# A stage of its own for the rotated attention: earlier keys and values, two output banks, another order of steps

**Trace summary.** How to read it: one execution, slowest core, us unless ns; L and a number is a source line. 1 busy time by engine, 2 the same in 40 slices (tenths; PEclk the granted TensorE clock), 3 DMA queues, 4 the chain that set the end, 5 groups by cost and what they waited for, 6 DMA issues and landing times. The chain is left out here.

```text
span 2588.3 us, 34763 instructions
## 1 busy us (share of the span) xinstructions
PE 2420.4 (94%) x11760; PEld 1959.3 (76%) x11760; DVE 1185.5 (46%) x2010; ACT 916.3 (35%) x2407; POOL 889.2 (34%) x673
## 2 busy tenths in 40 slices
PE   7999999999999889999999998669999999998999
PEld 5888888888888778877777776547777777776787
DVE  6322323223222434444344355757666666666322
ACT  5443344333443321124344352534333343333000
POOL 2323132231322087732232131125443444433432
PEclk9999999999999989999999999679999999999999
DMA  4112021110200032300000001121011110000111
GB/s 142 53 33 61 8 69 32 36 57 12 69 23 30 19 127 97 97 20 27 22 21 18 15 0 37 34 63 38 24 32 32 36 36 28 29 24 25 49 45 45
DMA packets 55904, 107.98 MB, mean 42 GB/s; under 512 B 7600, under 2 KB 12208, under 8 KB 55728
## 3 DMA queue, kind: packets, MB, share of 16 engines
q1 hardware_dynamic: 50384, 91.86, 11.8%
q0 software_dynamic: 3024, 11.01, 1.2%
q10 hardware_dynamic: 2448, 4.52, 0.5%
HBM read 105.27 MB, written 2.10 MB: 41 GB/s over the span
## 5 line engine op out<-in xcount | busy, mean ns | idle before, releaser
L64 PE MATMUL ps<-l_wo_hi,l_heads_hi 128*128 128x512 f32 (+1 forms) x640 | 259.9, 406 | 26.6 <-DVE all_x L800 16.7
L64 PE MATMUL ps<-all_xn_hi,l_wq_hi 128*128 128x512 f32 (+1 forms) x640 | 258.8, 404 | 0.0
L67 PE MATMUL ps<-all_xn_hi,l_wq_lo 128*128 128x512 f32 (+1 forms) x640 | 252.4, 394 | 0.0
L68 PE MATMUL ps<-all_xn_lo,l_wq_hi 128*128 128x512 f32 (+1 forms) x640 | 252.3, 394 | 0.0
L68 PE MATMUL ps<-l_wo_lo,l_heads_hi 128*128 128x512 f32 (+1 forms) x640 | 250.5, 391 | 0.0
L67 PE MATMUL ps<-l_wo_hi,l_heads_lo 128*128 128x512 f32 (+1 forms) x640 | 250.0, 391 | 0.0
L462 POOL TENSOR_TENSOR l_probs<-l_probs,l_recip 128x512 f32<-128x512 f32 (+1 forms) x96 | 127.3, 1326 | 312.2 <-DVE l_recip L778 312.2
L1690 POOL TENSOR_TENSOR l_probs<-l_probs,l_recip 128x512 f32<-128x512 f32 x64 | 66.7, 1042 | 484.4 <-DVE l_recip L1972 484.2
L64 PEld LDWEIGHTS ps<-l_wo_hi,l_heads_hi 128*128 128x128 f32 (+1 forms) x640 | 120.2, 188 | 66.4 <-issue 29.0
L64 PE MATMUL ps<-all_ctx_hi,l_wk_hi 128*128 128x512 f32 (+1 forms) x352 | 145.2, 412 | 8.5 <-POOL l_wk_lo L445 8.5
L1962 DVE TENSOR_TENSOR l_probs<-ps,l_bias 128x512 f32<-128x512 f32 x64 | 44.2, 691 | 220.2 <-PE ps L1762 220.1
(11 more groups left out here) (330 smaller groups left out, 5965.2 us busy)
## 6 DMA issues: line engine op xcount, KB each, us to landing
l_stage<-in_l_wq SPq DMA_DIRECT2D x64, 256.0 KB, 2.6
l_stage<-in_l_wo SPq DMA_DIRECT2D x64, 256.0 KB, 2.6
glu_scales<-in_glu_scale SPq DMA_DIRECT2D x21, 512.0 KB, 4.1
glu_stage<-in_glu_w POOLq DMA_DIRECT2D x21, 512.0 KB, 5.0
l_stage<-in_l_wv SPq DMA_DIRECT2D x40, 256.0 KB, 2.6
l_stage<-in_l_wk SPq DMA_DIRECT2D x40, 256.0 KB, 2.6
moe_stage<-in_experts SPq DMA_DIRECT2D x32, 256.0 KB, 2.5
l_stage<-in_l_wq SPq DMA_DIRECT2D x16, 192.0 KB, 2.4
```

What stands on the lines that cost most here:

```text
L64: ins = nc.tensor.matmul(out, wh, xh, start=first, stop=False)
L67: nc.tensor.matmul(out, wl, xh, start=False, stop=False)
L68: return nc.tensor.matmul(out, wh, xl, start=False, stop=last)
```

**Old kernel.**

| what | value |
|---|---|
| median of three runs | 2588.3 us |
| the profiled execution's own time | 2589.96 us |
| its span in the trace | 2588.3 us |
| granted TensorE clock over the span | 0.972 |
| TensorE matmul (PE) busy | 2420.4 us, 94% |
| TensorE weight load (PEld) busy | 1959.3 us, 76% |
| VectorE (DVE) busy | 1185.5 us, 46% |
| ScalarE (ACT) busy | 916.3 us, 35% |
| GpSimd (POOL) busy | 889.2 us, 34% |

**Reference program.**

```python
x = x + L3(_layernorm(x), ctx, ctx, mask, wq, wk, wv, wo)
# inside L3: 32 query heads, 8 key/value heads, head size 128
q = (query @ wq).reshape(bs, s, 32, 128).transpose(0, 2, 1, 3)
k = (key @ wk).reshape(bs, s, 8, 128).transpose(0, 2, 1, 3)
v = (value @ wv).reshape(bs, s, 8, 128).transpose(0, 2, 1, 3)
q, k = _rope(q), _rope(k)
scores = jnp.einsum('bhgqd,bhkd->bhgqk', q.reshape(bs, 8, 4, s, 128), k) / sqrt(128)
w = softmax(where(mask, scores, -1e9))
out = jnp.einsum('bhgqk,bhkd->bhgqd', w, v)
out = out.transpose(...).reshape(bs, s, 32 * 128) @ wo
```

**Change tried.** L3 gets a function of its own, last_attention_phase. The first group has its own list of steps in which norming (M, X), the splits of the first six weight pieces (Y, now in the order wk, wv, wq), keys and values of both halves and the mask (G) stand in one order; the other seven groups have a new list. All eight tiles are normed by ScalarE, one at a time into the probability buffers, and turned through the two output banks. Keys keep a buffer for each half. T and A share two PSUM banks (4 and 5), and O has two (6 and 7). The query weights' first high halves, which GpSimd rounded, are ScalarE's. TensorE waits for the engine's own count of the bank's last reader, in place of counters that VectorE raised by hand. The products, their number and their sizes are the same.

The diff, cut to its core:

```diff
--- before.py
+++ after.py
@@ -1522,15 +1522,6 @@
-L3 = Attention(
-    "l3", groups=8, dh=128, shared_kv=True, on_latents=False, scale=float(1 / np.sqrt(np.float32(128))),
-    bias=False, mask="float", rope=True,
-    order="aK0 aHK0 aQ0 W0 aHQ0 aQ1 aHQ1 aQ2 aV0 aHQ2 aS0 aE0 aQ3 aHQ3 aS1 aU0 aN0 aS2 aE1 W1 bV0 aN1 aS3 aT0 "
-          "aE2 aN2 bK0 aE3 aN3 aT1 bHK0 bQ0 W2 aT2 bHQ0 bQ1 aT3 bHQ1 bQ2 aA0 W3 bHQ2 bQ3 bS0 aA1 bS1 bE0 aO0 "
-          "bHQ3 bN0 aA2 bS2 W4 bE1 aO1 bN1 aA3 bT0 W5 bS3 bE2 bN2 bT1 bE3 bN3 aO2 bT2 W6 bU0 W7 bT3 aO3 bA0 "
-          "bA1 W8 bO0 bA2 bO1 bA3 bO2 bO3 W9")
...
 
+LAST_FIRST_GROUP = (
+    "aM0 Y0 aX0 Y1 Y2 aX1 aK0 Y3 Y4 aX2 aX3 aV0 bX0 aU0 Y5 bV0 aG0 bK0 aQ0 aQ1 bX1 aS0 aQ2 bX2 aS1 bU0 bX3 aQ3 aE0 "
+    "aN0 aE1 aE2 W0 aS2 aN1 bQ0 aN2 aS3 bQ1 aT0 bQ2 W1 bS0 aN3 aT1 aE3 aT2 bQ3 aT3 W2 bS1 aA0 W3 bS2 aA1 bE0 bE1 "
+    "bS3 bN0 aA2 aO0 aO1 bE2 aA3 bE3 bN1 bN2 bN3 bT0 aO2 W4 bT1 bT2 bT3 aO3 bA0 bA1 bO0 bA2 W5 W6 bA3 bO1 W7 bO2 W8 "
+    "bO3 W9 ")
+LAST_GROUPS = (
+    "aQ0 aK0 aQ1 aQ2 W0 aQ3 aS0 aV0 aS1 aS2 aE0 W1 aN0 aE1 aU0 bV0 aN1 aS3 aN2 aE2 aT0 aE3 W2 aN3 bK0 aT1 bQ0 W3 "
+    "aT2 aT3 bQ1 aA0 aA1 bS0 bU0 bE0 bQ2 bS1 aO0 bE1 bS2 bN0 bE2 bQ3 aA2 bN1 aO1 bN2 aA3 bS3 bT0 W4 bN3 W5 bE3 bT1 "
+    "aO2 bT2 W6 bT3 aO3 bA0 bA1 bO0 bA2 W7 bA3 W8 bO1 W9 bO2 bO3 ")
...
+def last_attention_phase(nc, G, d):
+    NJ, NG, dh = 4, 8, P
+    FIRST, REST = in_steps(LAST_FIRST_GROUP), in_steps(LAST_GROUPS)
+    KINDS, TURNED = ("K", "Q"), ("K", "V", "U", "Q")
+    HEADS = 2 * NJ
+    ROTATED = HEADS + 2
+    STAGES, NW, NY = 5, 10, 6
+    PROJ, SCORE, TURN, OUT = 0, 2, 4, 6
+    P_RING, H_RING = 4, 2
+    SCALE = float(1 / np.sqrt(np.float32(dh)))
+
+    with ExitStack() as ctx:
+        t = Tiles(nc, ctx, "l3")
+        wq, wk, wv = t.pair("wq", [P, C, NJ * dh]), t.pair("wk", [P, C, dh]), t.pair("wv", [P, C, dh])
+        wo = t.pair("wo", [dh, NJ, D])
+        stage = t.sb("stage", [P, STAGES, D])
+        q, k = t.sb("q", [dh, NJ, HALF]), t.sb("k", [dh, 2, HALF])
+        straight, crossed = t.sb("straight", [P, 2, HALF]), t.sb("crossed", [P, 2, HALF])
+        valuesT, v = t.sb("valuesT", [dh, HALF]), t.pair("v", [P, 2, HB * dh])
+        probs = t.sb("probs", [P, P_RING, HB * P])
+        probsT = t.pair("probsT", [P, NJ, HB * P])
+        heads = t.pair("heads", [dh, H_RING, NJ * P])
...
+        def piece(n):
+
+            if n < NJ:
+                return "wo", wo[0][:, n, :], wo[1][:, n, :]
+            if n < NJ + 2:
+                name, w = (("wk", wk), ("wv", wv))[n - NJ]
+                return (name,) + tuple(half[:].rearrange("p c o -> p (c o)") for half in w)
+            return "wq", wq[0][:, n - NJ - 2, :], wq[1][:, n - NJ - 2, :]
...
+            for n in range(NY):
+                load(0, NJ + n, n)
+                if n == 0:
+                    sp.dma_start(cos[:], d["cos"]).then_inc(table_in, 16)
+                    sp.dma_start(sin[:], d["sin"]).then_inc(table_in, 16)
+                if n == NY - 2:
+                    sp.dma_start(mask_raw.rearrange("p (b k) -> p b k", b=B), d["l3_mask"].rearrange("b q k -> q b k")
+                                 ).then_inc(mask_in, 16)
...
+            def bank_turned(g, steps, step):
+
+                uses = [s for s in steps if s[1] in "TA"]
+                at = uses.index(step)
+                if at < 2 and steps is FIRST:
+                    return
+                half, kind, n = uses[at - 2]
+                before = 0 if at >= 2 else 1
+                if kind == "T":
+                    pe.wait_ge(turned_out, (g - before) * HEADS + head_no(half, n) + 1)
+                else:
+                    pe.wait_ge(heads_out, (g - before) * B + batch_no(half, n) + 1)
...
+            def group(g, steps, more):
+                at_start = steps is FIRST
+                for half, kind, n in steps:
+                    i, m = head_no(half, n), batch_no(half, n)
+                    if kind in TURNED:
+                        if kind in ("K", "V"):
+                            pe.wait_ge(w_ready, g * NW + ("K", "V").index(kind) + 1)
+                        if kind == "Q" and n == 0 and half == 0:
+                            pe.wait_ge(w_ready, g * NW + NY)
+                        if at_start and kind == "Q" and n == 0:
+                            pe.wait_ge(xn_out, HB * (half + 1))
+                        job(g, steps, half, kind, n)
+                    elif kind == "X":
+                        pe.wait_ge(h_ready, m + 1)
+                        if m >= 2:
+                            pe.wait_ge(xn_out, m - 2 + 1)
+                        for c in range(C):
+                            col = slice(c * P, (c + 1) * P)
+                            last = nc.tensor.transpose(G.ps[:, OUT + m % 2, col], norm_slot(m)[:, col], G.ident[:])
+                        last.then_inc(xn_turned, 1)
...
+                    elif kind == "O":
+                        if m == 0:
+                            pe.wait_ge(w_ready, g * NW + NY + NJ)
+                            if at_start:
+                                pe.wait_ge(xn_out, B)
+                        pe.wait_ge(heads_out, g * B + m + 1)
+                        pe.wait_ge(added, g * B + m + 1)
+                        for j in range(NJ):
+                            last = product(nc, G.ps[:, OUT + m % 2, :],
+                                           at(heads, ALL, m % H_RING, slice(j * P, (j + 1) * P)),
+                                           at(wo, ALL, j), j == 0, j == NJ - 1)
+                        last.then_inc(projected, 1)
...
+        @block.scalar
+        def _(a):
+            def high_half(n, place):
+                a.wait_ge(staged[(NY + n) % STAGES], place)
+                nc.scalar.copy(piece(n)[1], stage[:, (NY + n) % STAGES, :]).then_inc(w_hi, 1)
+
+            def normed(tile):
+                nc.scalar.activation(norm_slot(tile), G.x[:, tile, :], ACT.Identity, bias=shift[:, tile:tile + 1],
+                                     scale=rstd[:, tile:tile + 1]).then_inc(h_ready, 1)
+
+            def group(g, steps, more):
+                for half, kind, n in steps:
+                    i, m = head_no(half, n), batch_no(half, n)
+                    if kind == "Y":
+                        high_half(NJ + n, n // STAGES * 16 + 16)
+                    elif kind == "W" and (more or n < NJ):
+                        if n == 0:
+                            a.wait_ge(projected, g * B + H_RING)
+                        elif n >= NJ:
+                            last_use = (1, ("K", "V")[n - NJ], 0) if n < NJ + 2 else (1, "Q", NJ - 1)
+                            a.wait_ge(job_done, g * (ROTATED + 4) + job_no(steps, last_use) + 1)
+                        high_half(n, g * (NW // STAGES * 16) + (NY + n) // STAGES * 16 + 16)
+                    elif kind == "M":
+                        a.wait_ge(moments, 1)
+                        nc.scalar.activation(root[:], var_eps[:], ACT.Sqrt).then_inc(rooted, 1)
+                        a.wait_ge(scaling, 1)
+                        normed(0)
+                    elif kind == "X":
+                        if m + 1 < B:
+                            if m + 1 >= P_RING:
+                                a.wait_ge(xn_turned, m + 1 - P_RING + 1)
+                            normed(m + 1)
+                        a.wait_ge(xn_turned, m + 1)
+                        nc.scalar.copy(G.xn[0][:, :, m * P:(m + 1) * P],
+                                       G.ps[:, OUT + m % 2, :].rearrange("p (c t) -> p c t", c=C)).then_inc(xn_hi, 1)
+                    elif kind in ("V", "U"):
+                        bank = G.ps[:, PROJ + job_no(steps, (half, kind, n)) % 2, :]
+                        a.wait_ge(job_done, g * (ROTATED + 4) + job_no(steps, (half, kind, n)) + 1)
+                        if kind == "V":
+                            nc.scalar.copy(valuesT[:], bank).then_inc(values_out, 1)
+                        else:
+                            nc.scalar.copy(v[0][:, half, :], bank).then_inc(v_hi, 1)
...
+                    elif kind == "X":
+                        cols = slice(m * P, (m + 1) * P)
+                        dve.wait_ge(xn_hi, m + 1)
+                        nc.vector.tensor_tensor(
+                            G.xn[1][:, :, cols], G.ps[:, OUT + m % 2, :].rearrange("p (c t) -> p c t", c=C),
+                            G.xn[0][:, :, cols].bitcast(F32), ALU.subtract).then_inc(xn_out, 1)
...
+                    elif kind == "O":
+                        dve.wait_ge(projected, g * B + m + 1 + H_RING)
+                        x = G.x[:, m, :]
+                        nc.vector.tensor_tensor(x, x, G.ps[:, OUT + m % 2, :], ALU.add).then_inc(added, 1)
+                        if not more:
+                            dve.wait_ge(added, g * B + m + 1 + 2)
+                            tile_stats(nc, G, m)
...
 PHASES = [
     lambda nc, G, d, out: first_attention_phase(nc, G, d),
```

(2 more changed lines are left out.)

245 lines of the change are left out of this document (added).

**Forecast.** The prediction took TensorE, 94% busy, to bound the rotated attention. From 2588.3 us it took 25 us for the body and 7 us for the start, giving 2556 us, range 2547 to 2571 us.

**After the run.** The edit saved 1.2% of the run time.

The kernel after takes 2556.66 us (median of 4 runs, 2553.95 to 2558.55) against 2588.07 us before (4 runs): ratio 0.9877, 95% interval 0.986 to 0.9894. That is 31.4 us less, and the profiled span fell from 2588.3 to 2555.3 us, 33.0 us.

A forecast was written before the change was run, and what follows sets the result against it.

The forecast's parts named there:

- The main cause: Rotated attention's body: second banks remove nearly all of TensorE's 16.1 us before probability transposes and 13.3 us before output products.
- TensorE bounds the stage: Rotated attention, 1880 to 2360 us: TensorE is busy 94%, no other engine passes 66%; only its idle time can be gained.
- The size of the body: All eight groups of the rotated attention: TensorE's idle time falls from 38 to 10 us, giving back about 25 us.
- the 1.6% of the first attention: TensorE's idle share in the first attention, with two output banks already; at that share eight groups idle 10 us.
- The start: Stage start: first query product stays near 1741 to 1746 us with three key and value jobs fewer behind it; 7 us gained.
- The other side: Whole stage: new bank-sharing waits equal the 29.4 us removed, ScalarE's start loses 6 us; 2594 us, chance of slower 0.03.

**Why the prediction was right, and which of its steps was not.**

The times of the whole set, in us:

| steps of groups two to eight | new banks | one output bank | all banks of before |
|---|---|---|---|
| new order | 2556.66 | 2593.93 | 2657.16 |
| order of before | 2550.15 | 2573.54 | 2588.97 |

The order of before stands in groups two to eight of these kernels; the first group keeps its new list (in the second row of the table with one step moved). The first group in us, from the last sum of the stage before to its own last sum, and the mean of groups two to seven, from the traces:

| kernel | first group | a later group |
|---|---|---|
| before | 100.4 | 79.78 |
| the change | 92.0 | 76.36 |
| norming ahead of keys and values | 101.8 | 76.67 |
| one output bank | 99.6 | 80.83 |
| new banks, order of before | 91.5 | 75.44 |
| one output bank, order of before | 98.0 | 77.89 |
| all banks and order of before | 108.7 | 78.62 |

**The main cause: PSUM banks.** The forecast was 2556 us, from 25 us in the body of the stage, where output projections and transposes would no longer wait for a single bank, and 7 us at its start. The kernel took 2556.66 us. With one output bank in the changed kernel it took 2593.93 us, and with all banks of before 2657.16 us, both more than the 2588.07 us of the kernel before, so there is no gain without them. In the order of before, where the old waits can be compared, the second output bank alone is worth 2573.54 - 2550.15 = 23.4 us, 6.5 us of it in the first group and 2.44 us in each later one. The shared pair for transposes and head products is worth 2588.97 - 2573.54 = 15.4 us, of which 10.8 us fall in the first group and 0.74 us in each later one. The Trainium skill (Perfetto Trace Analysis, Matmuls) says that independent groups of matmuls should rotate through banks so that one is emptied while the next is filled. The runs agree, with these numbers beside it.

**TensorE bounds the stage: right.** Its 2209 matmuls in six groups stayed, and the period fell from 79.78 to 76.36 us.

**The size of the body: right in the sum, wrong in its parts.** The forecast took the stage's idle share from 6% to the 1.6% of the first attention, 28 us over eight groups, and called it 25 us; measured after the first group were 24.9 us in seven. But idle time fell only from 27.6 to 16.0 us in six groups, to 3.5% of the stretch and not 1.6%. Two errors cancelled, and that they were of like size is luck. A wait costs more than its idle time: in the order of before, going back to one output bank makes four waits a group that show 1.33 us and cost 2.44 us. The trace models the end of a matmul 0.39 us after its start while the next starts after 0.23 us, so the last one before a wait hides 0.16 us of it as busy time; the first matmul after a wait is followed about 0.1 us late. Of the body's 20.5 us, 9.0 came out of busy time. On the other side a new wait came in, which the forecast had not: the transposes, free of their bank, wait 10.6 us in six groups for GpSimd's division of the probabilities.

**The order of steps: left out of the sum.** The forecast gave it no term. With the new banks and the order of before in groups two to eight the kernel took 2550.15 us, 6.5 us less than the change. The last transpose of groups two to seven waits 1.8 us for the division in the new order and 0.8 us in the old one. The traces point to one overlap: in the new order VectorE's last scaling of a maximum falls into a weight split on GpSimd and takes 1.05 us in place of 0.17 us. In the last group, which has no such split, that scaling takes 0.17 us, the wait is 0.9 us, and the group takes 75.33 us in the new order and 75.40 us in the old. No run moved that split alone, so this part is read from the traces and not shown by an experiment. The order also makes the kernel depend on the banks: going from two output banks to one costs 37.3 us in it and 23.4 us in the old.

**The parts of the body, from the runs.** In us for each group of 79.78: the second output bank -2.44, the shared pair of banks -0.74, the rest of the new function -1.16, the new order +0.92, which makes 76.36. The split goes by one path of edits; since order and banks work on each other, another path gives other shares. The forecast had no term for the rest of the function (7.0 us less in six groups) or for the order (5.5 us more), and it is luck too that they nearly cancel. What in the rest of the function gives 1.16 us stays open: the waits on the reader's own count, the second buffer of keys, the order of the weight pieces and the table loads of ScalarE that are gone weren't taken apart.

**The start: right, 7 us forecast, 8.3 us measured** at the end of the first group. The first query product started at 1744.25 us, about where it had, with three more of the four key and value jobs done, as forecast; at 36 matmuls every 0.23 us these are 8.4 us. With all norming put ahead of the keys and values again the kernel took 2566.33 us, 9.7 us more, and its first group took 9.8 us more. The place needs the new banks as well: with all banks of before, and the order of before in the later groups, the first group took 108.7 us, more than the 100.4 us of the kernel before. The forecast treated banks and start as separate terms.

**The other side did not come.** Transposes and head products do share two banks where they had three, but that pair is the better use: TensorE's wait before transposes for the low half of the turned probabilities fell from 16.1 to 2.4 us, and going back from the pair to three banks cost 15.4 us in the order of before. ScalarE, with all norms and the high halves of the weights, did not hold the start up: the first query product started 0.08 us from where it had.

**What to carry to other kernels.**

Where one engine bounds a stage and waits often and briefly for the engine that empties its bank, count the waits as well as their sum: here each cost about 0.28 us more than the idle time that the trace shows. A second bank and an order of steps have to be tried apart: the order that was made with the banks cost 6.5 us on them, and 68 us without. Freed of one wait, the bound engine meets the next, here the chain that ends in GpSimd's division, so that chain should be looked through for small operations that another engine stretches.

**What the runs showed of the hardware.**

- A wait of 2.14 us on TensorE in a stretch that had run at the full clock was followed by matmuls of 0.63 us at a pitch of 0.43 us, the 1.2 GHz level. In four of six groups the granted clock was 0.98 and the group took 81.3 us; in the other two, with the same waits, it was 1.00 and the group took 79.8 us. What decides between them isn't shown. The Trainium skill (TensorE: Matmul & The Clock Gate, A second HAM failure mode) tells of a kernel in which short idle times between groups of matmuls make the clock go back and forth. With one output bank in the changed kernel this trace agrees; with two, the clock stayed at 1.00 in the body.
- An operation of VectorE on 128x4 numbers took 1.05 us in place of 0.17 us while GpSimd ran a 128x512 subtraction with both inputs in SBUF, and ended within 0.02 us of it, at the same place in each of groups two to seven. In the eighth group, without that subtraction, it took 0.17 us. The Trainium skill (SBUF — State Buffer, Who interferes with whom) states that the two engines share a pair of ports that one holds for a whole instruction while the other waits. This trace agrees.
- With all banks of before in the new order the transposes waited 40.8 us in six groups, up to 3.2 us, and the granted clock of the stretch was 0.96. Six groups took 532.6 us there and 471.7 us in the order of before on the same banks: of the 60.9 us more, 41.1 are idle time of TensorE and 19.8 are busy time, with the same 2209 matmuls.
